# Gate pass turned by DMA transposes, normalised rows kept in memory, a new opening and a new last pass

**Trace summary.** One profiled execution on the slowest core, in us unless ns is written; L12 is line 12 of the kernel. 1 busy time (PEld: TensorE's weight loads), 2 busy tenths in 40 slices (PEclk: granted clock), 3 DMA queues, 4 the chain that ended last, 5 costly groups with the idle time before them and its releaser, 6 DMA issues.

```text
span 1879.8 us, 27602 instructions
## 1 busy us (share of the span) xinstructions
PE 1557.2 (83%) x8551; PEld 675.2 (36%) x8551; DVE 1215.4 (65%) x2230; ACT 700.9 (37%) x1098; POOL 916.3 (49%) x919
## 2 busy tenths in 40 slices
PE   0689969889888899788888888888887799888883
PEld 0345423333333333243333333333333444453331
DVE  7788734545545555456766667767667666458996
ACT  2266622222222222212333332333333577425554
POOL 3000046666666666646666666666663000016776
PEclk9799989999999999978999999999999799989996
DMA  5389777777777777746666666666675422333332
GB/s 180 129 282 326 274 240 222 231 222 223 225 227 228 228 219 233 209 129 192 196 195 196 195 195 199 194 196 195 196 204 141 156 82 81 115 110 105 136 134 83
DMA packets 149271, 353.64 MB, mean 188 GB/s; under 512 B 24773, under 2 KB 30551, under 8 KB 149155
## 3 DMA queue, kind: packets, MB, share of 16 engines
q0 software_dynamic: 62720, 205.57, 37.5%
q1 hardware_dynamic: 84926, 145.42, 23.1%
q10 hardware_dynamic: 1509, 1.21, 0.2%
HBM read 287.93 MB, written 65.38 MB: 188 GB/s over the span
## 4 chain that ended last, share of the span: by engine, by line
PE 38%; DVE 17%; another core or an unknown queue 14%; issue 13%; ACT 10%; POOL 3%; DMA 3%; DVEq 1%; ACTq 0%; SPq 0%; POOLq 0%
PE bank L1550 26%; PE bank L1659 4%; PE bank L1633 4%; POOL rows L850 3%; PE bank L1649 3%; ACT mb L642 2%; ACT part L636 2%; DVE res L1511 2%; DVE st L1058 1%; ACT qT L663 1%; PE bank L1592 1%; DVE zr L1539 1%; DVE st L1516 1%; DVE zl L1092 1%
## 5 line engine op out<-in xcount | busy, mean ns | idle before, releaser
L850 POOL DMA_INDIRECT rows<-y_rows,idxT x784 | 765.0, 976 | 613.4 <-issue 396.3
L1164 DVE SCALAR_TENSOR_TENSOR acc<-bank,maskt,acc 128x512 f32 x392 | 275.6, 745 | 144.4 <-remote 55.9
L642 ACT ACTIVATE mb<-bank,ones,ncols 128x512 f32<-128x512 f32 x98 | 76.2, 777 | 583.8 <-remote 351.7
L1659 PE MATMUL bank<-part,plc 128*128 128x512 f32 x392 | 218.6, 638 | 24.7 <-issue 15.8
L1550 PE MATMUL bank<-KVP,qT 128*128 128x512 f16 x588 | 171.8, 454 | 69.0 <-ACT qT L663 65.4
L1649 PE MATMUL bank<-rows,hots 128*32 128x512 f16 x2352 | 194.3, 401 | 26.7 <-issue 22.5
L1550 PE MATMUL bank<-Wg,xtb 128*128 128x512 f16 x588 | 143.8, 397 | 25.8 <-DVE xtb L1103 25.6
L636 ACT COPY part<-bank 128x512 f32<-128x512 f32 x196 | 112.5, 574 | 138.8 <-remote 75.7
L1550 PE MATMUL bank<-Wk,xta 128*128 128x512 f16 x588 | 147.9, 405 | 0.0
L1184 DVE SCALAR_TENSOR_TENSOR kf<-bank,cols,mb 128x512 f32<-128x512 f32 x49 | 36.7, 749 | 159.6 <-ACT mb L645 81.4
L1550 PE MATMUL bank<-Wq,xta 128*128 128x512 f16 x588 | 136.7, 382 | 0.0
(11 more groups left out here) (278 smaller groups left out, 2319.1 us busy)
## 6 DMA issues: line engine op xcount, KB each, us to landing
xta<-xt_rows SPq DMA_DIRECT2D x98, 256.0 KB
x_rows<-xhl SPq DMA_DIRECT2D x49, 256.0 KB, 2.3
xt_rows<-xtb SPq DMA_DIRECT2D x49, 256.0 KB, 2.4
y_rows<-yb SPq DMA_DIRECT2D x49, 256.0 KB, 2.4
rows<-y_rows,idxT POOLq DMA_INDIRECT x784
xr<-x_rows SPq DMA_DIRECT2D x49, 256.0 KB
zt_rows<-ztg SPq DMA_DIRECT2D x49, 256.0 KB, 2.0
acc<-in_x SPq DMA_DIRECT2D x48, 256.0 KB, 3.1
```

The lines of the kernel that those rows point to most:

```text
L642: nc.scalar.activation(mb[:, :], of[:, :], ACT.Relu, scale=ncols[:, col:col + 1], bias=ones[:, 0:1]).then_inc(f_min, 1)
L850: pool.indirect_dma_start(out=rows[:, slot].rearrange("p a d -> p (a d)"), out_offset=None, in_=y_rows, in_offset=bass.IndirectOffsetOnAxi ...
L1164: nc.vector.scalar_tensor_tensor(out=flat(acc, tile + m), in0=placed_bank(s)[:, :], scalar=maskt[:, m, s:s + 1], in1=flat(acc, tile + m), ...
L1659: nc.tensor.matmul(placed_bank(s)[:, :], plc[:, s // WG % 3, s % WG, :], part32[:, s % 2, :], start=True, stop=True).then_inc(placed, 1)
```

**Old kernel.**

| | before |
|---|---|
| time, median of 3 runs | 1877.65 us (1872.72 to 1888.48) |
| profiled execution, its own time | 1881.62 us |
| its span | 1879.8 us |
| mean granted TensorE clock | 0.930 |
| TensorE busy | 1557.2 us (83%) |
| VectorE busy | 1215.4 us (65%) |
| ScalarE busy | 700.9 us (37%) |
| GpSimd busy | 916.3 us (49%) |
| DMA moved | 353.64 MB, mean 188 GB/s |

**Task.**

```python
def reference(x, src, dst, edge_weight, ...):        # x: 6250 x 512 f32, 100000 edges sorted by dst
    xn = layernorm(x)
    gnn = segment_sum(edge_weight[:, None] * xn[src], dst, 6250) @ gnn_w + gnn_b
    q, k = elu(xn @ Wq + bq) + 1, elu(xn @ Wk + bk) + 1       # 8 heads of 64
    v = xn @ Wv + bv
    kv = einsum('bshd,bshe->bhde', k, v)
    z = 1 / einsum('bshd,bhd->bsh', q, k.sum(axis=1))
    x = x + gnn + einsum('bshd,bhde,bsh->bshe', q, kv, z).reshape(b, s, 512) @ Wp + bp
    u = layernorm(x)                                          # the second norm
    gh = relu(u @ gfc1_w.T + gfc1_b)
    g = (gh @ gfc2_w.T + gfc2_b).mean(over the rows)          # one gate vector of 8
    W1m, b1m = W1 + g . tv_W1, b1 + g @ tv_b1                 # tv_W1: 8 x 256 x 512
    W2m, b2m = W2 + g . tv_W2, b2 + g @ tv_b2                 # tv_W2: 8 x 512 x 256
    lng, lnb = ln_g + 0.03 * (tv_ln_g - ln_g).sum(0), ln_b + 0.03 * (tv_ln_b - ln_b).sum(0)
    res = u + relu(u @ W1m.T + b1m) @ W2m.T + b2m
    return x + layernorm(res) * lng + lnb
```

**Change tried.** In the opening only `gnn_w` is loaded and scaled; K and Q weights, their scales and their low parts come in the last ticks of the first pass (`KQ_AT` is tile 40), with the packing of the edge list. The normalised row parts are not stored in the first pass; in the K part of the edge pass the raw rows of x are loaded and normalised again by ScalarE (twice) and VectorE (low part). The largest gate weight is taken during the edge pass. In the gate pass the 128x1024 f16 rows are turned by one DMA transpose a tile on the queue that also makes the stores, straight to `ztg`; the f32 normalised rows are stored to `z_rows`; GpSimd adds the last base to `acc` there, beside it. The expert weights load in the course of the pass, and TensorE merges `tv_W2` pair by pair. In the last pass the normalised rows are loaded from `z_rows`, the row sums come with `res` (`accum_out`), ScalarE squares, and VectorE makes the output in two operations a tile; GpSimd has no work there.

```diff
-                if exists(g, j):
-                    t = tile_at(g, j)
-                    sp.wait_ge(head.low, t + 1)
-                    sp.dma_start(row_tile(x_rows, t), xhl[:, j % 4].rearrange("p a d -> p (a d)")
-                                 ).then_inc(x_kept[j % 4], 16)
+                if isinstance(g, int) and tile_at(g, j) == KQ_AT:
+                    sp.wait_ge(tabled, 3)
+                    for k, (dest, w) in enumerate(((Wkraw, Wk), (Wqraw, Wq))):
+                        sp.dma_start(dest[:, :, :], w.rearrange("(c p) n -> p c n", p=P)).then_inc(w_loaded[k + 1], 16)
+                if isinstance(g, int) and tile_at(g, j) == KQ_AT + 1:
+                    pack_edges()
...
-                at_least(sp, m_done, t - 1)
-                sp.dma_start(xr[:, b].rearrange("p a d -> p (a d)"), row_tile(x_rows, t)).then_inc(xr_in[b], 16)
+                at_least(sp, xr_high, 2 * (t - 1))
+                if t < T - 1:
+                    sp.dma_start(xraw[:, b], row_tile(x[0:(T - 1) * P, :], t)).then_inc(xr_in[b], 16)
+                else:
+                    sp.dma_start(xraw[0:LAST, b], x[t * P:N, :]).then_inc(xr_in[b], 16)
...
+            def load_tv1(e):
                 sp.dma_start(tvW1[:, e], tv_W1[e].rearrange("(c p) d -> p c d", p=P)).then_inc(tv1_loaded, 16)
+            def load_tv2(i):
+                for e in TV2_PAIRS[i]:
+                    sp.dma_start(tvW2[:, e], tv_W2[e].rearrange("(c p) f -> p c f", p=P)).then_inc(tv2_loaded[i], 16)
+            def load_weights(at):
+                if at == 0:
+                    sp.dma_start(W1raw[:, :, :], W1.rearrange("(c p) d -> p c d", p=P)).then_inc(small_loaded, 16)
+                if at == 1:
+                    sp.dma_start(W2raw[:, :, :], W2.rearrange("(c p) f -> p c f", p=P)).then_inc(small_loaded, 16)
+                if 2 <= at < U:
+                    load_tv1(at - 2)
+                if KQ_AT <= at < KQ_AT + 2:
+                    load_tv1(U - 2 + at - KQ_AT)
+                if at == KQ_AT + 2:
+                    load_tv2(0)
             def tail_stores(g, j):
-                g1, j1 = back(g, j, 1)
+                if exists(g, j):
+                    t, b = tile_at(g, j), j % 2
+                    sp.wait_ge(tail.low, t + 1)
+                    waited(sp)
+                    free_group(sp, g, j)
+                    waited(sp)
+                    sp.dma_start_transpose(ztg[:, j // Q4, j % Q4].rearrange("p a c m -> p (a c) m"),
+                                           zhl[:, b].rearrange("p a d -> p (a d)")).then_inc(z_turned[b], 16)
+                    at_least(sp, z_kept[b], 16 * half_at(g, j))
+                    waited(sp)
+                    sp.dma_start(row_tile(z_rows, t), zn[:, b, :]).then_inc(z_kept[b], 16)
+                if isinstance(g, int):
+                    load_weights(tile_at(g, j))
+                g1, j1 = back(g, j, 2)
                 if exists(g1, j1):
                     t, b1 = tile_at(g1, j1), j1 % 2
-                    sp.wait_ge(tail.turned_out, t + 1)
+                    sp.wait_ge(z_turned[b1], 16 * half_at(g1, j1) + 16)
+                    waited(sp)
                     at_least(sp, tail.turned_kept[b1], 16 * half_at(g1, j1))
+                    waited(sp)
                     sp.dma_start(row_tile(zt_rows, t), ztg[:, j1 // Q4, j1 % Q4].rearrange("p a c m -> p (a c m)")
                                  ).then_inc(tail.turned_kept[b1], 16)
-            row_ticks(sp, tail_stores, T + 1)
+            row_ticks(sp, tail_stores, T + 2)
             for b in range(2):
                 sp.wait_ge(tail.turned_kept[b], 16 * ((T + 1 - b) // 2))
+                sp.wait_ge(z_kept[b], 16 * ((T + 1 - b) // 2))
             sp.wait_ge(gf_done, C * NQ)
-            for e in range(NE):
-                sp.dma_start(tvW2[:, e], tv_W2[e].rearrange("(c p) f -> p c f", p=P)).then_inc(tv2_loaded, 16)
+            for i in range(1, NE // 2):
+                load_tv2(i)
...
+            def load_z(t, b):
+                sp.dma_start(zq[:, b, :], row_tile(z_rows, t)).then_inc(z_in[b], 16)
+            for t in range(2):
+                load_z(t, t)
             def out_stores(g, j):
                 q = quad_at(g, j)
+                gn, jn = back(g, j, -2)
+                if exists(gn, jn) and exists(g, j):
+                    sp.wait_ge(res_made, tile_at(g, j) + 1)
+                    waited(sp)
+                    load_z(tile_at(gn, jn), j % 2)
...
+            def weight_high(k, w16, raw):
+                act.wait_ge(scales_made if k == 0 else kq_scales, 1)
+                nc.scalar.activation(w16[:, 0], raw[:, :, :], ACT.Copy, scale=scf[:, k:k + 1]).then_inc(high_made, 1)
...
                 if loop is head:
-                    at_least(act, x_kept[j % 4], 16 * quad_at(g, j))
-                at_least(act, loop.turned, t - ring + 1)
+                    at_least(act, loop.turned, t - ring + 1)
+                else:
+                    waited(act)
+                    at_least(act, z_kept[b], 16 * half_at(g, j))
                 waited(act)
-                for to in (dest[:, b, :], high):
-                    nc.scalar.activation(to, flat(acc, t), ACT.Identity, scale=rs[:, bass.ds(t, 1)],
-                                         bias=nb[:, bass.ds(t, 1)]).then_inc(loop.high, 1)
+                nc.scalar.activation(dest[:, b, :], flat(acc, t), ACT.Identity, scale=rs[:, bass.ds(t, 1)],
+                                     bias=nb[:, bass.ds(t, 1)]).then_inc(loop.high, 1)
+                if loop is tail:
+                    at_least(act, z_turned[b], 16 * half_at(g, j))
+                    waited(act)
+                nc.scalar.activation(high, flat(acc, t), ACT.Identity, scale=rs[:, bass.ds(t, 1)],
+                                     bias=nb[:, bass.ds(t, 1)]).then_inc(loop.high, 1)
...
+            def x_again(t):
+                b = t % 2
+                act.wait_ge(xr_in[b], 16 * (t // 2) + 16)
+                at_least(act, xr_low, t - 1)
+                at_least(act, m_done, t - 1)
+                for to in (xn32[:, b, :], xr[:, b, 0, :]):
+                    nc.scalar.activation(to, xraw[:, b, :], ACT.Identity, scale=rs[:, t:t + 1], bias=nb[:, t:t + 1]
+                                         ).then_inc(xr_high, 1)
...
-            def next_input(g, j):
-                t, b = tile_at(g, j), j % 2
-                at_least(act, res_made, t - 1)
-                waited(act)
-                nc.scalar.activation(zq[:, b, :], flat(acc, t), ACT.Identity, scale=rs[:, bass.ds(t, 1)],
-                                     bias=nb[:, bass.ds(t, 1)]).then_inc(zq_made, 1)
             def out_tick(g, j):
                 quad = quad_at(g, j)
-                gn, jn = back(g, j, -1)
-                if exists(gn, jn):
-                    next_input(gn, jn)
+                g1, j1 = back(g, j, 1)
+                if exists(g1, j1):
+                    t, par, i = tile_at(g1, j1), j1 // Q4, j1 % Q4
+                    act.wait_ge(mean_made, t + 1)
+                    at_least(act, squared, t)
+                    waited(act)
+                    nc.scalar.activation(squares[:, :], res[:, j1, :], ACT.Square, bias=negm[:, par, i:i + 1],
+                                         accum_out=dev2[:, par, i:i + 1]).then_inc(squared, 1)
                 if j % Q4 == 0 and not (isinstance(quad, int) and quad == 0):
-                    n = 1 if isinstance(quad, int) and quad == NQ else Q4
-                    act.wait_ge(two_made, quad)
-                    at_least(act, r_rec, quad - 1)
-                    nc.scalar.activation(sd4[:, 0:n], var4[:, (j // Q4 + 1) % 2, 0:n, 1], ACT.Sqrt, bias=epsc[:, :]
-                                         ).then_inc(r_std, 1)
-                g4, j4 = back(g, j, Q4)
-                if exists(g4, j4):
-                    t, b = tile_at(g4, j4), j4 % 2
-                    act.wait_ge(r_scale, quad_at(g4, j4) + 1)
-                    at_least(act, ob_made, t - 1)
-                    nc.scalar.activation(zr[:, b, :], res[:, j4, :], ACT.Identity, scale=rsr[:, j4 // Q4, j4 % Q4:j4 % Q4 + 1],
-                                         bias=nbr[:, j4 // Q4, j4 % Q4:j4 % Q4 + 1]).then_inc(zr_made, 1)
+                    last = isinstance(quad, int) and quad == NQ
+                    n = 1 if last else Q4
+                    act.wait_ge(squared, T if last else Q4 * quad)
+                    at_least(act, r_scale, quad - 1)
+                    nc.scalar.activation(sd4[:, 0:n], dev2[:, (j // Q4 + 1) % 2, 0:n], ACT.Sqrt, scale=1.0 / D,
+                                         bias=epsx[:, :]).then_inc(r_std, 1)
...
+            def tail_tick(g, j):
+                if exists(g, j):
+                    t = tile_at(g, j)
+                    pool.wait_ge(tail.high, 2 * t + 2)
+                    waited(pool)
+                    pool.tensor_tensor(flat(acc, t), flat(acc, t), lnbb[:, :], ALU.add).then_inc(based, 1)
```

(190 more changed lines are left out.)

200 lines of the change are left out of this document (121 added, 79 removed).

**Predicted.** Limits by stage: weight and edge work delaying the first pass, then TensorE; TensorE in the gate pass; VectorE in the last. Terms -8 + 5 - 7 - 7 - 20 - 5 = -42 gave 1836 us, range 1800 to 1925.

**After the run.** New time over old: 1.0039, so close to no change.

| | before | changed |
|---|---|---|
| time, median of 34 runs each | 1879.61 us (1872.72 to 1890.72) | 1888.25 us (1872.14 to 1906.97) |
| ratio to before | | 1.0039, 95% interval 1.0023 to 1.0055 |
| profiled execution, its own time | 1881.62 us | 1878.15 us |
| mean granted TensorE clock of it | 0.930 | 0.921 |

A forecast was written before the change was run, and what follows sets the result against it.

The forecast's parts named there:

- The last pass: Last pass: without GpSimd, VectorE falls from 3.6 us a tile to 3.2 with handoffs, near TensorE's 3.0; -20 us.
- The gate pass: Gate pass: TensorE freed of its turns, but a loop over two buffers keeps a tile near 3.2 us; about -5 us.
- Normalising again: Edge pass: two more ScalarE operations and one VectorE operation a tile, off the path but ahead of other work; +5 us.
- The opening: Opening: first pass starts about 15 us earlier, K and Q scaling returns at its end for about 7 us; net -8 us.
- The merge: Merge of the expert weights before the last pass: done pair by pair, it gives -7 us.
- Gate weights prepared early: Edge pass: preparing the gate weights early gives -7 us.

**Why the prediction was wrong.**

The forecast was 1836 us, a gain of 2%, from six terms; the runs gave 0.4% on the other side, inside the stated range of 1800 to 1925 us but in an outcome (within 1%) to which it gave a chance of 0.13. The main cause: the last pass did become 29 us shorter, even more than forecast, and two costs that were sized at 5 us and at nothing ate it. Normalising the rows again in the edge pass costs 0.8% (with the row parts stored and loaded instead, the kernel took 1875.63 us where the changed one took 1888.25), and the f32 row stores beside the DMA transposes in the gate pass cost 1.3% (without them 1866.72 us). With both away the kernel took 0.9845 of the time before, 29 us less (1841.84 us, on another chip, where the kernel before took 1869.98). What is missing from the 42 us of the forecast then lies mostly in three small terms, the opening, the merge and the gate weights: forecast at -22 us together, they came to about nothing in the traces.

**The last pass, forecast -20 us: as forecast or better.** The forecast had VectorE as the limit, freed by taking GpSimd's work away, until TensorE binds. VectorE's multiplication by the gain fell from 1311 to 742 ns, a tile from 3.7 to 3.1 us (first to last `res` 176.7 to 147.4 us), and TensorE became the limit with 48.70 of 50 us busy. In the other six traces with this pass it took 149.5 to 159.8 us, so the gain is 17 to 29 us in single traces. VectorE's statistics of `res`, 694 ns a tile, went out in the same change and an output operation of 751 ns came in, and no run put GpSimd's additions back, so how much is GpSimd's absence is read from the traces and not tested.

**The gate pass, forecast -5 us: wrong, +9 to +15 us.** The step that failed was to price the DMA transpose alone, at 2 to 3 us to landing, which was nearly right (3.1 us), and to leave the store of the f32 rows out of the sum. The forecast followed the loop over two buffers only for the transposed rows; the f32 rows have a loop of their own, and it was the longer one. Their store is issued behind the transpose, which waits for VectorE's low part and takes 1.25 us to issue, so it starts 3.8 us after the rows are written and lands 2.2 us later. With 0.8 us to write and 0.4 us until the next write that is 7.2 us for two tiles, 3.6 us a tile, and ScalarE waited 48.4 us for those stores. Without them a tile took 3.0 us. By pass times from the traces: turned by TensorE, 188.0 us with the f32 stores and 185.7 without (this one on another chip); turned by DMA, 195.1 (189.6 in a second trace of that part) and 172.8 (166.3 on that other chip). The stores cost TensorE's way 2 to 3 us and the DMA way 17 to 22 us. That the order on the one queue costs more of that than the crowding of the DMA engines is read from the traces: their share went from 0.21 to 0.79, but from the 9th to the 40th tile a plain store landed in 2.2 us where it took 2.1 with TensorE turning, and a transpose in 3.1 us with the f32 stores or without. Crowding shows in the last nine tiles, with the expert weights loading and a share of 0.94, where the means are 3.1 and 4.1 us. No run put the stores on another queue.

**Normalising again, forecast +5 us: right side, less than half the size.** The forecast said that this work, on engines busy 28 and 53%, lies off the path but ahead of other work in their order; the mechanism was right and the size was wrong. The added work stands in the in-order streams of ScalarE and VectorE in front of what TensorE needs: with the same 476 us of TensorE work the K part grew from 537.7 to 553.3 us, and its wait before the product of rows and keys from 13.1 to 33.1 us. That wait is 29.6 to 35.7 us in all four traces whose rows are normalised again and 12.4 to 15.3 us in the three with stored parts, and where the profile names what ended it, VectorE's low part of the rows has 14 to 26 us of it. In the kernels with parts undone the K part took 555.2 and 557.7 us with the normalising on one chip against 544.2 and 541.8 with stored parts, and 542.9 against 533.0 on another. Storing and loading the parts instead brought back 0.8%, though it adds 256 KB a tile to the first pass.

**The opening, forecast -8 us: about 0.** The start came 13 us earlier (15 forecast), and at tile 39 the pass was still 15 us ahead. Then two weights of 1 MB and the seven packing transfers went on the queue in front of the stores that free the buffers of the pass, with a first wait of 8.6 us, and the last ten tiles took 47.6 instead of 31.8 us. The forecast counted VectorE's work there as 7 us, and it was 12 us (31.3 us busy in those ten tiles against 19.4), and it did not count the queue. The pass ended 0.9 us later, and the K part began 2.4 us earlier. This is read from the traces; no run moved those loads.

**The merge, forecast -7 us: +2 us.** TensorE did finish the merged `W2` earlier, 30.0 us after the last gate product against 34.0. But the turned block of `W1` comes when it came before (VectorE takes it up 26.6 us after the last gate product, before 26.1), and the split of the `b2` row, which VectorE did while it waited for that block before, now stands behind it in the chain. VectorE in the changed kernel:

```profile
1677.51 0.16 DVE L1564 TENSOR_TENSOR b1m<-b1m,b1c 128x2 f32<-128x2 f32 x1
1686.26 0.69 DVE L1567 TENSOR_REDUCE mx<-bank 128x1 f32<-128x512 f32 x1 [8.59 <-PE bank L1959]
...
1691.88 0.67 DVE L1581 COPY b2f<-bank 1x512 f32<-1x512 f32 x1
...
1694.90 0.41 DVE L417 CAST b<-b2f 1x512 bf16<-1x512 f32 x1
1695.25 0.14 DVE L1583 TENSOR_REDUCE mx<-b1m 128x1 f32<-128x2 f32 x1
1695.41 1.42 DVE L1586 TENSOR_REDUCE mx<-bank 128x1 f32<-128x512 f32 x2
```

VectorE is idle for 8.6 us before the block, and the split fills the 3.4 us between 1691.88 and 1695.25, when TensorE had finished `W2` at 1689.7. So the look at `W2` begins 35.7 us after the last gate product, before at 34.2.

**Gate weights prepared early, forecast -7 us: -2 us.** From the last edge addition to the first gate product it was 27.4 us before and 25.8 us after; the first transposed quad, not the weights, now ends that wait.

What stays open: the traced execution of the changed kernel is 3 us shorter than the one before, its runs say 7 us longer. Its granted clock is lower, 0.921 against 0.930, most of all in the gate pass (0.86 from 1470 to 1640 us against 0.97), where TensorE is not the limit; no run held the clock and tested what that costs. The part from the K products to the last edge addition varied between 653.6 and 670.8 us over the traces of variants that do not differ there, so single traces don't settle differences of this size.

**What to carry to other kernels.**

When work moves from an engine to the DMA queues, follow every buffer of the stage from its writing to its release: what the queue waits for before it, what is issued ahead of it, and the landing. Here the transpose was a gain of 1.0% by itself and none when the store that frees another buffer stood behind it. Sum the DMA time of a tile too, but a share of 0.79 was not yet what held this stage. An engine with a share of 28% still delays the limiting one if the added work stands in front of what that one waits for. A stage that starts earlier is worth nothing until its end is seen to come earlier: look at what the removed work was traded for, and on which queue it waits now.

**What the runs showed of the hardware.**

A DMA transpose of a 128x1024 f16 tile from SBUF to SBUF took 1.25 us to issue against 0.33 us for a plain store, and 3.1 against 2.0 to 2.3 us to land (medians; with weight loads beside them, at a DMA share of 0.94, the means were 4.1 and 3.1 us). In the time of 43 transposes 46598 packets under 512 B went through the queues; with one plain store a tile it was 288 in 60 us. By the shares above it used 1.45 us of the 16 engines for 256 KB (262 thousand bytes), an estimate that takes 0.69 us for each plain store beside it; the kernel without the f32 stores gives 1.49 us in the same way (72.7% of 60 us, less 20 stores, for 20 transposes). That is 176 to 181 GB/s, where the plain store has 380 GB/s. The Trainium skill says otherwise: "Advanced Engine Details and Errata", section "X-Bar Transpose (TRN2)", has "TRN2 transpose DMAs are as fast as regular DMAs" and expects 350 to 400 GB/s; the estimate from the measured shares is half of that.
